# First attention of an eight-stage transformer stack: scores in four 32-row groups, softmax over four banks, sums from a ones column

**Profile.** One profiled execution on the slowest core, in us unless ns is written; L12 is line 12 of the kernel. 1 busy time (PEld: TensorE's weight loads), 2 busy tenths in 40 slices (PEclk: granted clock), 3 DMA queues, 4 the chain that ended last, 5 costly groups with the idle time before them and its releaser, 6 DMA issues. The chain is left out here.

```text
span 3189.7 us, 34777 instructions
## 1 busy us (share of the span) xinstructions
PE 2477.4 (78%) x11078; PEld 1803.8 (57%) x11082; DVE 1196.9 (38%) x2319; ACT 814.9 (26%) x2362; POOL 242.7 (8%) x454
## 2 busy tenths in 40 slices
PE   5788889978979885199999938999812888885645
PEld 2677745443323235188888827888702777774422
DVE  5422222225464655011111144434366323324457
ACT  2455301112121212022222114545300222221123
POOL 0111100100000000400000030010100000000310
PEclk8898779988989986599999969999965778777557
DMA  1100000000000002534434310000000001100000
GB/s 65 50 0 0 1 30 0 0 0 4 0 0 0 0 0 76 194 144 179 182 150 175 138 57 27 1 0 0 0 1 29 27 27 36 44 31 1 27 0 27
DMA packets 41074, 137.43 MB, mean 43 GB/s; under 512 B 4198, under 2 KB 32794, under 8 KB 36891
## 3 DMA queue, kind: packets, MB, share of 16 engines
q0 software_dynamic: 6384, 80.75, 6.7%
q1 hardware_dynamic: 34611, 55.67, 5.0%
HBM read 118.05 MB, written 18.35 MB: 43 GB/s over the span
## 5 line engine op out<-in xcount | busy, mean ns | idle before, releaser
L1591 PE MATMUL bank<-weights_b,expert_weights 128*128 128x256 f32 x1472 | 346.8, 381 | 1.7 <-ACT weights_b L1612 1.4
L1591 PEld LDWEIGHTS bank<-weights_b,expert_weights 128*128 128x128 f32 x1472 | 280.4, 191 | 43.6 <-issue 5.9
L1641 DVE TENSOR_TENSOR weights_b<-weights_b,bank 128x256 f32<-128x256 f32 x184 | 77.5, 421 | 438.7 <-ACT weights_b L1623 438.7
L375 PE MATMUL bank<-l_keys,q_l 128*128 (+1 forms) x1024 | 175.9, 332 | 32.1 <-POOL q_l L624 14.6
L1602 PE MATMUL bank<-expert_weights,weights_b 128*128 128x256 f32 x736 | 190.7, 382 | 3.6 <-DVE weights_b L1641 3.6
L375 PEld LDWEIGHTS bank<-l_keys,q_l 128*128 128x128 f32 x1024 | 163.5, 220 | 40.7 <-issue 40.1
L1623 ACT ACTIVATE weights_b<-bank 128x256 f32<-128x256 f32 x184 | 70.5, 383 | 389.7 <-PE bank L1591 389.7
L887 PE MATMUL bank<-xn_feat,weights_b 128*128 x320 | 150.0, 613 | 3.9 <-DVEq L1013 3.9
L1602 PEld LDWEIGHTS bank<-expert_weights,weights_b 128*128 128x128 f32 x736 | 136.3, 190 | 28.7 <-issue 12.2
L1121 PE MATMUL bank<-slot_attn,slot_values 128*128 128x512 f32 (+1 forms) x288 | 151.0, 628 | 0.0
L1121 PE MATMUL bank<-xn_feat,weights_a 128*128 128x512 f32 x288 | 141.8, 630 | 3.2 <-DVE slot_attn L1189 3.2
(11 more groups left out here) (400 smaller groups left out, 4152.8 us busy)
## 6 DMA issues: line engine op xcount, KB each, us to landing
weights_b<-in_L_gates SPq DMA_DIRECT2D x8, 2048.0 KB, 7.8
sorted_x<-weights_b SPq DMA_DIRECT2D x1, 5888.0 KB, 20.0
weights_b<-sorted_x SPq DMA_DIRECT2D x23, 256.0 KB, 10.7
sorted_y<-weights_b SPq DMA_DIRECT2D x23, 256.0 KB, 10.6
x_tok<-in_x SPq DMA_DIRECT2D x1, 2048.0 KB
out_x<-x_tok SPq DMA_DIRECT2D x4, 512.0 KB, 2.9
consts<-in_consts SPq DMA_DIRECT2D x1, 1343.0 KB
weights_b<-in_L_gates SPq DMA_DIRECT2D x1, 1280.0 KB, 6.1
```

The costliest lines, as they stand in the source:

```text
L375: mm = pe.matmul(c.banks[slot % a.R][:, j * a.NK:(j + 1) * a.NK], m.q[:, p, k, :], keys(i, h, kk), start=(kk == 0), stop=(kk == len(ks) - 1))
L1591: mm = pe.matmul(c.banks[m % 4][:, j * SG:(j + 1) * SG], w[:, o:o + P], xsT[:, p, k, :], start=(k == 0), stop=(k == KD - 1), skip_group_ch ...
L1641: dve.tensor_tensor(hT[:, m % 4, :], sg[:, m % 4, :], c.banks[m % 4][:, SG:2 * SG], ALU.mult).then_inc(s["h_ready"], 1)
```

**Old kernel.**

| | before |
|---|---|
| time, median of 3 runs | 3190.26 us (3189.07 to 3191.47) |
| span of the profiled execution | 3189.7 us |
| PE, DVE, ACT, POOL busy over the span | 78%, 38%, 26%, 8% |
| PE, DVE, ACT, POOL busy in 200 to 260 us, in the attention loop | 53.17, 18.01, 31.05, 11.11 us of 60.00 |
| mean granted TensorE clock there | 0.90 |
| first and last start of a score matmul of this stage | 96.7 us, 354.0 us |

**Computes.**

```python
# B=2, N=1024, C=256, H=16 heads of D=16, context y of M=154 rows a batch
q = (x @ Wq.T + bq).reshape(B, N, H, D).transpose(0, 2, 1, 3)
k, v = split(y @ Wkv.T + bkv)                  # each B, H, M, D
q = _layernorm(q, q_gamma, q_beta) * SCALE
k = _layernorm(k, k_gamma, k_beta)
attn = jax.nn.softmax(jnp.einsum('bhnd,bhmd->bhnm', q, k), axis=-1)
out = jnp.einsum('bhnm,bhmd->bhnd', attn, v)
out = out.transpose(0, 2, 1, 3).reshape(B, N, C)
return out @ Wproj.T + bproj
# ...
x = x + jnp.tanh(g_xattn[0]) * _L0_xattn_ref(_layernorm(x, axis=-1), ctx_1024, ...)
```

**Patch.** The first attention no longer uses `attention` but a loop of its own, unrolled over the 16 tiles. A head pair shares a group of 32 rows: eight matmuls of 32 rows x 308 columns, straight from `xnT`, stand for sixteen of 128 rows x 154; each half (8 heads) fills four banks, two heads a bank. VectorE takes the maxima of all four banks in one instruction and subtracts them in a second, which writes SBUF. ScalarE takes two exponentials a half, one for the first 128 keys and one for the last 26. The values have a 17th column of ones, so the matmul gives the sums. The output's transposes and projection stand between the transpose batches of the next tile. The projection's bias is added to x by GpSimd, from a 128 x 256 copy that is loaded at the start. The preparation writes four key tensors instead of sixteen.

```diff
-        self.banks = [ctx.enter_context(nc.psum_tensor(f"bank{i}", [P, 512], F32)) for i in range(8)]
+        self.psum = ctx.enter_context(nc.psum_tensor("bank", [P, 8, 512], F32))
+        self.banks = [self.psum[:, i, :] for i in range(8)]
...
+L0S, L0T, L0O, L0Y = 0, (4, 5), 6, 7
+HV = 17
...
-        kb = c.sb(ctx, "l0_keys", [P, B * 16 * M])
-        vm = c.sb(ctx, "l0_values", [P, B * D])
-        vl = c.sb(ctx, "l0_values_last", [P, B * 4 * 64])
+        kb = c.sb(ctx, "l0_keys", [P, B, KD, 2 * M])
+        vm = c.sb(ctx, "l0_values", [P, B, 16, HV])
+        vl = c.sb(ctx, "l0_values_last", [P, B, 4, 4, HV])
+        bias = c.sb(ctx, "l0_bias_wide", [P, D])
...
         with ExitStack() as prep:
             layer0_prepare(c, prep, w_nat, wv, kb, vm, vl)
-        m = AttentionMemory(c, ctx, a, "_l0")
-        s = Sems(c, ATT + TAIL)
+        pr = c.sb(ctx, "l0_p", [P, 2, 16, M])
+        pl = c.sb(ctx, "l0_p_last", [P, 2, 16 * ML])
+        pt = c.sb(ctx, "l0_pt", [P, 20, P])
+        nmax = c.sb(ctx, "l0_nmax", [P, 2, 16])
+        rsum = c.sb(ctx, "l0_rsum", [P, 2, 16])
+        osb = c.sb(ctx, "l0_osb", [P, D])
+        ot = c.sb(ctx, "l0_ot", [P, KD, P])
+        s = Sems(c, "bias_loaded bias_scaled biased scores_ready maxed shifted exped turned p_evac o_ready recips osb_ready "
+                    "o_turned ot_evac y_ready y_free stat aggr eps_added rstd centred xn_ready")
+
+        def score_banks(hf):
+            return c.psum[:, L0S:L0S + 4, 0:2 * M].rearrange("p g (j k) -> p g j k", j=2)
+
+        def weights_of(hf, t):
+            return pr[:, t % 2, 8 * hf:8 * hf + 8, :].rearrange("p (g j) k -> p g j k", j=2)
+
         with c.nc.Block() as block:
             @block.sync
             def _(sp):
+                sp.dma_start(bias[:, :], c.dram["wide_biases"][:, 0:D]).then_inc(s["bias_loaded"], 16)
                 load_next(c, sp)
 
-            def finish(dve, t, p, first):
-                tail_dve(c, dve, s, t, p, first, c.banks[YB][:, 0:D], 0)
-
-            attention(c, block, s, a, m, Parts(
-                q_pe=None, q_act=None, keys=lambda i, h, kk: kb[:, at(i, 16 * M, h * M, M)],
-                values=lambda i, h: vm[:, at(i, D, h * 16, 16)], left=lambda i, g: vl[0:104, at(i, D, g * 64, 64)], mask=None, stage=stage_tile(c, s, a, m, c.xnT),
-                project=(lambda i, k: wo[:, k, :], c.vrow("L0_xattn_bproj")), finish_dve=finish,
-                finish_pool=lambda pool, t, p: tail_pool(c, pool, s, t, p)))
+            @block.tensor
+            def _(pe):
+                def scores(t, hf):
+                    b, n = t // TB, 2 * t + hf
+                    if n:
+                        pe.wait_ge(s["shifted"], n)
+                    for g in range(4):
+                        lanes = slice(32 * g, 32 * g + 32)
+                        mm = pe.matmul(c.banks[L0S + g][:, 0:2 * M], c.xnT[lanes, hf, t * P:(t + 1) * P], kb[lanes, b, hf, :],
+                                       start=True, stop=True)
+                    mm.then_inc(s["scores_ready"], 1)
+
+                def turn(t, j):
+                    n = 5 * t + j
+                    pe.wait_ge(s["exped"], 2 * t + (1 if j < 2 else 2))
+                    if n >= 2:
+                        pe.wait_ge(s["p_evac"], n - 1)
+                    for q in range(4):
+                        src = pr[:, t % 2, 4 * j + q, 0:P] if j < 4 else pl[:, t % 2, 4 * q * ML:4 * (q + 1) * ML]
+                        r = P if j < 4 else 4 * ML
+                        mm = pe.transpose(c.banks[L0T[n % 2]][0:r, q * P:(q + 1) * P], src, c.ident[:, :])
+                    mm.then_inc(s["turned"], 1)
+
+                def values(t):
+                    b = t // TB
+                    pe.wait_ge(s["p_evac"], 5 * (t + 1))
+                    o = c.banks[L0O]
+                    for g in range(4):
+                        pe.matmul(o[:, g * 4 * HV:(g + 1) * 4 * HV], pt[0:4 * ML, 16 + g, :],
+                                  vl[0:4 * ML, b, g, :, :].rearrange("p j d -> p (j d)"), start=(g == 0), stop=False, skip_group_check=True)
+                    for h in range(16):
+                        mm = pe.matmul(o[:, h * HV:(h + 1) * HV], pt[:, h, :], vm[:, b, h, :], start=False, stop=True, skip_group_check=True)
+                    mm.then_inc(s["o_ready"], 1)
+
+                def turn_out(t):
+                    pe.wait_ge(s["osb_ready"], t + 1)
+                    for k in range(KD):
+                        mm = pe.transpose(c.banks[L0O][:, k * P:(k + 1) * P], osb[:, k * P:(k + 1) * P], c.ident[:, :])
+                    mm.then_inc(s["o_turned"], 1)
+
+                def project(t):
+                    pe.wait_ge(s["ot_evac"], t + 1)
+                    if t >= 2:
+                        pe.wait_ge(s["y_free"], t - 1)
+                    for k in range(KD):
+                        mm = pe.matmul(c.banks[L0Y][:, t % 2 * D:(t % 2 + 1) * D], ot[:, k, :], wo[:, k, :], start=(k == 0),
+                                       stop=(k == KD - 1), skip_group_check=True)
+                    mm.then_inc(s["y_ready"], 1)
+
+                scores(0, 0)
+                scores(0, 1)
+                for t in range(T):
+                    if t + 1 < T:
+                        scores(t + 1, 0)
+                    turn(t, 0)
+                    turn(t, 1)
+                    if t:
+                        turn_out(t - 1)
+                    turn(t, 2)
+                    turn(t, 3)
+                    if t:
+                        project(t - 1)
+                    turn(t, 4)
+                    if t + 1 < T:
+                        scores(t + 1, 1)
+                    values(t)
+                turn_out(T - 1)
+                project(T - 1)
+
+            @block.scalar
+            def _(act):
+                def exps(t, hf):
+                    act.wait_ge(s["shifted"], 2 * t + hf + 1)
+                    v, heads = pr[:, t % 2, 8 * hf:8 * hf + 8, :], slice(8 * hf * ML, 8 * (hf + 1) * ML)
+                    act.activation(v[:, :, 0:P], v[:, :, 0:P], ACT.Exp)
+                    act.activation(pl[:, t % 2, heads].rearrange("p (h k) -> p h k", k=ML), v[:, :, P:M], ACT.Exp).then_inc(s["exped"], 1)
+
+                def evacuate(t, j):
+                    n = 5 * t + j
+                    r = P if j < 4 else 4 * ML
+                    act.wait_ge(s["turned"], n + 1)
+                    act.activation(pt[0:r, 4 * j:4 * j + 4, :], c.banks[L0T[n % 2]][0:r, :], ACT.Copy).then_inc(s["p_evac"], 1)
+
+                def out(t):
+                    act.wait_ge(s["o_turned"], t + 1)
+                    act.activation(ot[:, :, :], c.banks[L0O][:, 0:D], ACT.Copy).then_inc(s["ot_evac"], 1)
+
+                exps(0, 0)
+                exps(0, 1)
+                for t in range(T):
+                    evacuate(t, 0)
+                    evacuate(t, 1)
+                    if t:
+                        out(t - 1)
+                    for j in range(2, 5):
+                        evacuate(t, j)
+                    if t + 1 < T:
+                        exps(t + 1, 0)
+                        exps(t + 1, 1)
+                out(T - 1)
+
+            @block.vector
+            def _(dve):
+                def shift(t, hf):
+                    n = 2 * t + hf
+                    most = nmax[:, t % 2, 8 * hf:8 * hf + 8].rearrange("p (g j) -> p g j", j=2)
+                    dve.wait_ge(s["scores_ready"], n + 1)
+                    dve.tensor_reduce(most, score_banks(hf), AX.X, ALU.max, negate=True).then_inc(s["maxed"], 1)
+                    dve.wait_ge(s["maxed"], n + 1)
+                    dve.tensor_tensor(weights_of(hf, t), score_banks(hf), most.unsqueeze(3).broadcast_to([P, 4, 2, M]),
+                                      ALU.add).then_inc(s["shifted"], 1)
+
+                def normalise(t):
+                    o = c.banks[L0O][:, 0:16 * HV].rearrange("p (h d) -> p h d", d=HV)
+                    dve.wait_ge(s["o_ready"], t + 1)
+                    dve.reciprocal(rsum[:, t % 2, :], o[:, :, 16]).then_inc(s["recips"], 1)
+                    dve.wait_ge(s["recips"], t + 1)
+                    dve.tensor_tensor(osb[:, :].rearrange("p (h d) -> p h d", d=16), o[:, :, 0:16],
+                                      rsum[:, t % 2, :].unsqueeze(2).broadcast_to([P, 16, 16]), ALU.mult).then_inc(s["osb_ready"], 1)
+
+                def residual(t):
+                    xt = tok(c.x, t)
+                    dve.wait_ge(s["y_ready"], t + 1)
+                    dve.wait_ge(s["biased"], t + 1)
+                    dve.scalar_tensor_tensor(out=xt, in0=c.banks[L0Y][:, t % 2 * D:(t % 2 + 1) * D], scalar=c.tg[:, 0:1], in1=xt,
+                                             op0=ALU.mult, op1=ALU.add).then_inc(s["y_free"], 1)
+                    dve.wait_ge(s["y_free"], t + 1)
+                    dve.bn_stats(c.stats[:, t, 0:6], xt).then_inc(s["stat"], 1)
+                    dve.wait_ge(s["stat"], t + 1)
```

(81 more changed lines are left out.)

**Forecast.** TensorE was taken to bound the stage at 17.05 us a tile; about 5 us less leaves 12.1. 16 x 4.6 us = 73 us plus 4 us from fewer key copies gave 3113 us, range 3090 to 3140.

**Outcome.** Faster: a run takes 2.9% less time than it did.

| | before | after |
|---|---|---|
| time, median | 3190.86 us (4 runs, 3189.07 to 3193.73) | 3101.8 us (4 runs, 3098.24 to 3104.02) |
| ratio | | 0.971, 95% interval 0.9694 to 0.9726 |
| span of the profiled execution | 3189.7 us | 3095.8 us |
| PE, DVE, ACT busy, 140 to 200 us (before: 200 to 260) | 53.17, 18.01, 31.05 us | 59.84, 37.72, 28.65 us |
| granted clock there | 0.90 | 0.78 |

A forecast was written before the change was run, and what follows sets the result against it.

The forecast's parts named there:

- the largest term: First attention's scores: 16 score records in about five steps instead of eight each half, 2.9 us a tile, 3.3 us less.
- fewer key copies: In the preparation: fewer key copies save 4 us in all.
- Pauses: TensorE's loop: output transposes and projection move between the transpose batches and fill pauses, another 1 us a tile.
- Bias: Projection in the loop: leaving out the bias matmul saves 0.69 us a tile.
- handovers: From tile to total: a little lost in handovers, so 16 x 4.6 us = 73 us where a tile saves 5 us.
- The two side sums: Kernel time by overlap of row groups in the scores: about 3137 us with none, 3095 us with full overlap.
- VectorE and ScalarE: In the loop: VectorE some 8 us a tile, its reduction 1.7 us; ScalarE loses 256 small exponentials; both leave the path free.
- The way to a slower kernel: Single score banks chain scores, subtraction, exponentials and transposes: 19 us a tile, 3222 us; chance of slower 0.02.

**Why the prediction was right.**

The prediction said 3113 us, 77 less than before; the kernel took 3101.8, 89 less. The bound and the mechanism were right: TensorE's work a tile sets the pace, and the change shortens it. The forecast of the tile was closer than its terms deserve, and that part is luck: the largest term was too small, and the clock's loss, which was left out, made up for it.

- **The main cause.** TensorE set the pace of the first attention's loop, and the change shortened a tile there from 17.05 to 11.98 us. With the score matmuls spread over all 128 rows again, and nothing else changed but the key copies this needs, the kernel took 3143.19 us, 41 more: the overlap of matmuls in four groups of 32 rows is the largest single part. With the output's transposes and projection put back to their old places alone it took 33 us more, with the bias matmul put back alone 21 more. With all three undone it took 3194.23 us, 0.13% above the kernel before. That accounts for the whole gain, the fewer key copies among it; the shares overlap and don't add up exactly.
- **Scores.** A half of a tile's scores is eight records in the trace (an f32 matmul is two). The prediction had no row for overlapping row groups and assumed that eight would take the time of five, 2.9 us a tile, 3.3 less than before. No run shows five: eight records take 0.80 us at full clock where over all 128 rows they take 2.24, the time of about three, 2.8 times as fast. Measured were 0.80 + 1.41 = 2.21 us a tile, 4.0 less. This was the mis-sized term. The Trainium skill, page "TensorE: Matmul & The Clock Gate", section "Measured speedup vs the span model", states 3.07 times for four row groups of 32 at 512 columns. The trace here agrees roughly, 2.8 times at full clock and 3.2 at the lower one, at 308 columns of f32.
- **Pauses.** Moving the output's work between the transposes was put at 1 us a tile. TensorE's idle time fell from 6.83 us in 60 to 0.16, about 1.9 us a tile. With the old order put back alone it was 1.3 us a tile, so that much is the order's, and the term was nearly right; the other 0.6 us went with the rest of the change. The old order cost 33 us in all, 2.1 a tile, more than its pauses: the clock was 0.73 with it instead of 0.78.
- **Bias.** 0.69 us a tile was the right size of the matmul, but undoing it cost 21 us, not 11, with a clock lower still (0.77 over 140 to 200 us and 0.74 over 200 to 240, against 0.78 and 0.80).
- **The clock** wasn't in the sum beyond the scores. Its mean fell from 0.90 to 0.78 and took some of this back: in one tile the eight transposes behind the scores took 1.97 us where they took 1.09 before. Scores, idle time and bias together are 6.6 us a tile, but a tile got only 5.1 shorter. So the larger gains and this loss nearly cancel, and 12.1 us a tile was forecast and 11.98 measured.
- **From tile to total.** The prediction gave away 0.4 us a tile to handovers, 16 x 4.6 = 73 us. No such loss showed: sixteen tiles gave 81 us, and the start and end of the loop another 5.6, 86.7 us together. The 4 us for fewer key copies were about right: the first score matmul starts 4.2 us earlier, and the key copies took 1.25 us instead of 4.72. The two side sums don't follow from their terms: without overlap the score records take 4.6 us instead of 2.9, which gives 3140 us and not 3137 (with the scores over all 128 rows 3143.19 were measured), and if all four groups ran at once it gives 3085 and not 3095. The forecast uses neither.
- **VectorE and ScalarE** stayed off the path, as said. VectorE was busy 37.72 us of 60, about 7.5 us a tile (forecast 8); the reduction over four banks took 1.44 us, not 1.7. ScalarE's relief was worth nothing: with one exponential a head and its sum read again, the kernel took 3097.35 us. The way to a slower kernel was a single set of score banks that chains the engines, 3222 us. In the loop it didn't come: the banks were emptied while TensorE did values and transposes. Only at the stage's start did the scores wait for VectorE, 3.03 and 3.04 us.

**What to carry to other kernels.**

Where a head's depth is small, give neighbouring matmuls different groups of 32 rows instead of padding the contraction to 128 rows with zeros: as many columns then took 0.80 us instead of 2.24. Each group had a PSUM bank of its own in both runs; whether that is needed was not tried. Once the other engines have slack, look for what TensorE waits on between two matmuls and put independent work there; 1.3 us of pauses a tile, with the lower clock that went with them, cost 33 us over 16 tiles. Batching the softmax on engines with slack gained nothing by itself here, so check by the window rows which engine has none before rewriting the rest.

**What the runs showed of the hardware.**

- In the kernel after, TensorE's clock fell to 0.50 with TensorE busy throughout: 4.80 of 4.80 us at 0.95, then 3.60 of 3.60 us at 0.50. The Trainium skill, page "TensorE: Matmul & The Clock Gate", section "HAM oscillation — how this bites in real kernels", gives idle gaps of TensorE as what sends the clock down. In the kernel before, a pause of 0.72 us did stand ahead of the slow stretch; after, none did, so here gaps aren't the only cause. What else is stays open.
- The mean granted clock moved with most edits, over 140 to 200 us 0.90 before, 0.78 after, 0.84 with the scores over all 128 rows, 0.73 with the old order. So a TensorE microsecond taken out or put in was worth more or less than itself: up to 4.5 us of scores more a tile made it 2.2 longer, a bias matmul of 0.69 us made it 1.6 longer.
- Eight score records in four groups of 32 rows took 0.80 us at full clock and 1.41 at the lower one; over all 128 rows they took 2.24 and 4.45.
- A ScalarE exponential of 128 elements with a sum is two records that overlap: 0.30 and 0.19 us, one pair every 0.29 us.
